# A four-layer image block on one core: y of two scan directions turned through DRAM, 37 pair tiles, two image buffers, and other rates between the streams

## The chip, the cores and the metric

The kernel runs on one NeuronCore of a Trainium2 chip. The metric is device time in microseconds (us) of one launch. Three runs of the kernel before gave 1276.49 us in the median (1266.28 to 1299.99).

## The reference

The input is 4 images (samples) of 96 channels with 32 x 32 = 1024 pixels. Four layers follow one another.

```python
# layer 0: bilinear form of a 3x3 box mean p over channel pairs
p = box3x3(group_norm(x)) / 9
x = x + einsum('nlod,nld->nlo', einsum('nlc,ocd->nlod', p, weight * mask), p) + bias
# layer 1: project, depthwise 3x3 + silu, four scan directions, gate, three convolutions, squeeze gate
xz = einsum('bchw,oc->bohw', group_norm(x), in_proj_w); xi, z = split(xz)
xi = silu(conv3x3_depthwise(xi))
xs = stack([xf, xf reversed, xt, xt reversed])       # xf: pixels by rows, xt: pixels by columns
y  = scan of each direction                          # dt, b, c projected from xs
ys = y1 + y2 + (y3 + y4 turned back to rows)         # 192 channels
u  = layer_norm(ys) * z
t  = conv1x1 -> conv3x3_depthwise (384 channels) -> conv1x1;  x = x + t + t * gate(t)
# layers 2 and 3, on tokens: linear attention, then a feed-forward with fp8 operands
t = t + attention(layer_norm(t));  t = t + ffn(layer_norm(t))
```

## The kernel before

All five engines run their own instruction list, and semaphores order them. Work on a sample is written as Python generators, one per layer and engine: `layer0(s)`, `layer1_in(s)`, `layer1_out(s)` and `layers23(s)`. Each `yield` carries the name of a stage, and `lay()` merges them: the main stream is layer 1 of sample s, and beside it go layers 2 and 3 of sample s - 1 and layer 0 of sample s + 1. After each step of the main stream, a side stream advances by the rate that its table (`L23_BESIDE`, `L0_BESIDE`) holds for the stage. All engines are merged by the same tables, so a rate sets the order on each of them. Every engine runs its list strictly in that order: an instruction that waits holds back all that stands behind it.

The stages of a sample are "in" (group norm, input projection), "conv" and "convb" (depthwise convolution of channels 0 to 127 and of the rest, nine taps each on VectorE), "proj" (x projection and the tables T_b and T_c), "dt" (16 chunks of 128 tokens), "hs" (chunk states), "wh" (y of directions 2 and 3, tokens by columns), "nat" (y of directions 0 and 1, tokens by rows), "ln", "c1", "c2" (27 taps on VectorE, L1062) and "se".

Layer 0 forms products of channel pairs: a tile of 128 pair products is brought by a DMA (L341, into one of five ring slots), multiplied on VectorE (L1044) with a row block of `rep`, and contracted on TensorE (L377) into `px` with four matmul passes. There are 39 such tiles to a sample. What they need comes first: VectorE sums the 3x3 box into `pooled` (L1028 to L1034), SP writes `pooled` to DRAM twice (L320), reads it back replicated into `rep` (L326, L329), and then starts the ring loads (L341).

In "wh", y of a chunk is made with channels on partitions: six matmuls (L480, L481) of two channel parts, and ScalarE copies every second chunk into `y34`, which turns columns into rows on the way (L780, L781). In "nat", y of a chunk is made with tokens on partitions, three matmuls (L498, L501, L502), and two more (L499, L500) with the identity turn the `y34` chunk and add it. ScalarE copies the sum to `YS` (L788). In both, `gram()` makes a 128 x 128 product per direction (L466), and VectorE masks it (L1102).

An image stays in `x0` until group norm of layer 1 has read it. ScalarE then copies it to `xa` (L693), which the end of layer 1 adds (L1215), and SP loads the next image into `x0` (`move`). After the last sample, its layers 2 and 3 run alone.

## Time and profile before

| | |
|---|---|
| median of three runs | 1276.49 us (1266.28 to 1299.99) |
| profiled execution: its own time / its span | 1281.7 us / 1279.9 us |
| busy: TensorE / VectorE / ScalarE / GpSimd | 69% / 54% / 26% / 9% of the span |
| mean granted clock of TensorE | 0.806 of full |
| start to the first l0_out (layer 0 of sample 0 alone) | 0 to 138.3 us |
| samples 0, 1, 2, 3 (one x update to the next) | 250.1, 292.5, 290.2, 233.5 us |
| layers 2 and 3 of sample 3 alone | about 75 us at the end |

In rows of windows the columns after the length are busy us with the instruction count of PE (TensorE's matmuls), PEld (its weight loads), DVE (VectorE), ACT (ScalarE) and POOL (GpSimd), then the granted clock of TensorE, the mean busy share of the DMA engines and GB/s. A clock of 1.00 is 2.4 GHz and 0.50 is 1.2 GHz; what lies between is a mix of both within the window. Timeline rows merge instructions of one line that follow one another ("x4"); a bracket gives idle time ahead of them and what ended it.

### The profile page before, as it was taken

The numbers are of one execution on the slowest core, as the hardware profiler recorded it, in microseconds if no ns is written. First come the engines' busy times: TensorE is split into PE (matmuls) and PEld (weight loads), VectorE is DVE, ScalarE is ACT, GpSimd is POOL, SyncE is SP. The second block draws the span as 40 slices with busy tenths as digits, with TensorE's granted clock in tenths as the row PEclk, the third lists the DMA queues.
The fourth block names the chain that finished last, engine by engine and source line by source line (L and its number), as shares of the span: only waits on it lengthen the run. The fifth ranks groups of instructions, "written<-read, shape, count | busy, mean of one in ns | idle before, by whom it ended". The sixth has DMA issues, their size and how long they took to land.

```text
span 1279.9 us, 9350 instructions
## 1 busy us (share of the span) xinstructions
...
## 2 busy tenths in 40 slices
...
GB/s 341 250 293 148 54 134 119 51 67 99 181 83 12 38 148 70 50 66 96 174 105 13 16 157 82 50 50 110 159 123 0 0 1 1 1 14 0 0 1 12
DMA packets 32190, 107.81 MB, mean 84 GB/s; under 512 B 5560, under 2 KB 6656, under 8 KB 32128
## 3 DMA queue, kind: packets, MB, share of 16 engines
...
## 4 chain that ended last, share of the span: by engine, by line
PE 50%; DVE 32%; ACT 8%; issue 5%; DMA 4%; SPq 0%; POOL 0%; ACTq 0%; DVEq 0%; POOLq 0%
PE px L377 13%; DVE arena L1062 11%; DVE ring L1044 4%; PE pb L437 4%; PE pb L480 3%; DMA ring<-pool_dram 3%; PE pa L466 2%; PE pc L578 2%; PE pb L481 2%; PE pc L603 2%; PE pb L502 1%; ACT arena L772 1%; PE pa L400 1%; PE pb L498 1%; DVE ln L1003 1%
## 5 line engine op out<-in xcount | busy, mean ns | idle before, releaser
L377 PE MATMUL px<-ring,wsym 128*96 128x512 f32 x624 | 317.3, 648 | 103.9 <-DVE ring L1044 103.9
L1044 DVE TENSOR_TENSOR ring<-rep,ring 128x1024 f32<-128x1024 f32 x156 | 193.2, 1253 | 37.3 <-DMA ring<-pool_dram 35.5
L377 PEld LDWEIGHTS px<-ring,wsym 128*96 128x96 f32 x624 | 102.0, 174 | 283.4 <-issue 162.9
L1062 DVE SCALAR_TENSOR_TENSOR arena<-arena,cols 128x1024 f32<-128x1024 f32 (+1 forms) x160 | 187.9, 1175 | 3.2
L1102 DVE TENSOR_TENSOR arena<-pa,k_tri 128x256 f32<-128x256 f32 x64 | 27.2, 425 | 164.8 <-PE pa L466 164.8
L1381 POOL TENSOR_TENSOR arena<-arena 128x384 f32<-128x384 f32 x64 | 72.6, 1141 | 126.2 <-ACT arena L762 126.2
L437 PE MATMUL pb<-w_dt,arena 128*128 128x384 f32 x128 | 59.8, 551 | 0.0
L559 PE MATMUL pa<-arena,w_c 128*96 128x512 f32 x48 | 33.6, 840 | 35.5 <-ACT arena L838 35.5
L838 ACT ACTIVATE arena<-arena,derived 128x1024 f32<-128x1024 f32 x12 | 14.9, 1240 | 158.8 <-DVE arena L1062 158.8
L613 PE MATMUL pc<-k_id,XN 128*96 128x128 f32 x64 | 22.5, 430 | 41.0 <-ACT XN L709 40.7
L709 ACT ACTIVATE XN<-XT,ln 128x96 f32<-128x96 f32 x128 | 47.5, 455 | 7.4 <-DVE ln L1016 7.3
L480 PE MATMUL pb<-arena 128*128 128x128 f32 (+1 forms) x256 | 44.1, 295 | 0.0
L772 ACT ACTIVATE arena<-pb 16x192 f32<-16x192 f32 x112 | 36.0, 321 | 30.9 <-PE pb L454 29.2
L622 PE MATMUL pc<-x,w1q 96*128 96x512 fp8e5 x48 | 20.1, 498 | 30.3 <-DVE x L1250 17.8
L1384 POOL MEMSET arena<- 128x3468 f32 x4 | 12.0, 2991 | 305.7 <-DVE stats L1176 305.7
L578 PE MATMUL pc<-XN 128*97 128x97 f32 x128 | 24.5, 351 | 19.8 <-ACT XN L709 19.8
L1376 POOL COPY arena<-arena 128x1024 f32<-128x1024 f32 (+1 forms) x8 | 15.8, 1969 | 236.1 <-DVE arena L1079 227.3
L454 PE MATMUL pb<-arena 128*32 128x192 f32 x224 | 28.1, 400 | 13.4 <-ACT arena L772 9.6
L1254 DVE TENSOR_SCALAR wide<-wide,derived 128x1024 f16<-128x1024 f16 x24 | 16.9, 704 | 36.6 <-ACT wide L875 36.0
L875 ACT ACTIVATE wide<-pc 128x512 f16<-128x512 f32 x48 | 26.1, 595 | 38.3 <-PE pc L622 38.2
L466 PE MATMUL pa<-arena 32*128 32x128 f32 x256 | 33.5, 340 | 2.5 <-DVE arena L1102 1.9
L762 ACT ACTIVATE arena<-pb 128x384 f32<-128x384 f32 x64 | 31.3, 490 | 13.4 <-PE pb L437 12.9
(228 smaller groups left out, 1264.3 us busy)
## 6 DMA issues: line engine op xcount, KB each, us to landing
ring<-pool_dram SPq DMA_DIRECT2D x156, 512.0 KB, 4.1
rep<-pool_dram SPq DMA_DIRECT2D x12, 512.0 KB, 5.7
pool_dram<-pooled SPq DMA_DIRECT2D x24, 128.0 KB, 2.4
...
```

The source lines that it names most:

```text
L377: last = mm(px[0:C, cs], wsym[:, t * C:(t + 1) * C], slot(n)[:, cs], start=(t == 0), stop=(t == NPAIR - 1), skip_group_check=True)
L437: mm(q[:, 0:2 * E], chunk(T_b, i % NCH), W["w_dt"][:, turn * 2 * E:(turn + 1) * 2 * E], start=True, stop=True).then_inc(ev["d_mm"], 1)
L466: last = mm(pa[:, b * HL:b * HL + CH], chunk(T_b[d, :], c), chunk(T_c[d, :], c), start=True, stop=True)
L480: mm(dst, VT[:, NCH + c, b, e], g[:, b, :], start=(b == 0), stop=False)
L559: last = mm(pa[0:C, h * HL:(h + 1) * HL], W["w_c3"][:, m * C:(m + 1) * C], c2_acc[m][:, h * HL:(h + 1) * HL], start=(m == 0), stop=(m == 2 ...
L578: mm(P23[0][0:C1, 0:C1], XN[:, c, :], XN[:, c, :], start=(c == 0), stop=(c == NCH - 1))\
L709: fn(XN[:, c, 0:C], XT[:, c, :], ACT.Identity, scale=ln_r[:, c:c + 1], bias=ln_nb[:, c:c + 1]).then_inc(ev["ln_n"], 1)
L762: fn(DLT[:, i % 4, :, :], pb[:, i % 2 * HL:i % 2 * HL + 2 * E].rearrange("p (d e) -> p d e", d=2), ACT.Exp, accum_out=dsum[:, i:i + 1]).th ...
L772: last = fn(HS[Q * d:Q * d + N, NCH - 2 - k if odd else k + 1, :], hp[Q * d:Q * d + N, :], ACT.Copy)
L1044: v.tensor_tensor(slot(n), row(rep, PAIRS[t][1]), slot(n), mul).then_inc(ev["pair_pp"], 1)
L1062: ins = v.scalar_tensor_tensor(img(acc), src, w, img(acc), mul, add)
L1381: g.tensor_tensor(VT[:, i, :, :], DLT[:, i % 4, :, :], XB[:, i, 0:E].rearrange("p (d e) -> p d e", d=1).broadcast_to([128, 2, E]), ALU.mul ...
```

## The change

Four things change together.

1. Pair tiles: 39 become 37. The three diagonal blocks take four tiles each and share one last tile of 96 rows, whose first factor is `pooled` itself. The weights are brought in pieces of 13, 12 and 12 tiles.
2. y of directions 2 and 3 is made like that of directions 0 and 1: tokens on partitions, three matmuls to a chunk. ScalarE copies each chunk to `Y34` and stores it from its own DMA queue into a DRAM buffer, by columns; after the eighth, a new stage "turn" begins, in which ScalarE waits for the stores and issues two loads that read the buffer back by rows into `Y34n`. The identity matmuls are gone, and VectorE now adds `Y34n` to the PSUM chunk while it writes `YS`, in place of ScalarE's copy.
3. Two image buffers: `x0[s % 2]`; the copy to `xa` is gone. An image is loaded as soon as the sample two before it has written its result (`l1_out`), the second one after the setup.
4. Both tables of rates are new, with rates for "turn".

```diff
+LAST = [(p, p // Q * Q + (p + Q // 2) % Q) for p in range(C)]
...
-    + [(DIAG[j][t], j) for j in range(3) for t in range(5)]
+    + [(DIAG[j][t], j) for j in range(3) for t in range(4)] + [(LAST, 4)]
...
-PCOLS = NPAIR * C // NPC
+PIECE = [0, 13, 25, NPAIR]
...
-L0_BESIDE = {"in": 0, "conv": 0.6, "convb": 0.6, "proj": 0, "dt": 0.3, "hs": 0.3, "wh": 0.4, "nat": 0.4, "ln": 0.5, "c1": 1, "c2": 0.75, "se": 0}
+L0_BESIDE = {"in": 0.75, "conv": 0.8, "convb": 0.5, "proj": 1.2, "dt": 0.35, "hs": 0.5, "wh": 0.3, "turn": 3, "nat": 0.3, "ln": 0.6, "c1": 1, "c2": 0.35, "se": 0}
...
             spread(0)
-            move(1)
-            for s in range(NB):
+            sp.wait_ge(ev["setup"], 1)
+            load(1)
+            for s in range(1, NB):
+                spread(s)
                 if s + 1 < NB:
-                    spread(s + 1)
-                if s + 2 < NB:
-                    move(s + 2)
+                    sp.wait_ge(ev["l1_out"], s)
+                    load(s + 1)
...
-                    mm(y, g[:, 0, :], VT[:, c, 0, :], start=True, stop=False)
-                    mm(y[:, 0:128], chunk(y34[0], c), KC["k_id"][:, :], start=False, stop=False, skip_group_check=True)
-                    mm(y[:, 128:E], chunk(y34[1], c), KC["k_id"][0:EB, 0:EB], start=False, stop=False, skip_group_check=True)
-                    mm(y, chunk(T_c[0:64, :], c), HS[0:64, c, :], start=False, stop=False)
-                    mm(y, g[:, 1, :], VT[:, c, 1, :], start=False, stop=True).then_inc(ev["w_y"], 1)
-                    yield "nat"
+                    mm(y, g[:, 0, :], VT[:, turn * NCH + c, 0, :], start=True, stop=False)
+                    mm(y, chunk(T_c[d, :], c), HS[d, c, :], start=False, stop=False)
+                    mm(y, g[:, 1, :], VT[:, turn * NCH + c, 1, :], start=False, stop=True).then_inc(ev["w_y"], 1)
+                    yield "wh" if turn else "nat"
+                    if q == NCH - 1:
+                        yield "turn"
...
+                def store(c):
+                    act.wait_ge(ev["w_o"], s * NCH + c + 1)
+                    to = y_dram.rearrange("(h w) e -> w h e", w=HW)
+                    act.dma_start(to[4 * c:4 * c + 4, :, :], Y34[:, c, :]).then_inc(ev["y_out"], 16)
...
+                    act.wait_ge(ev["w_y"], s * TURNS + c + 1)
+                    fn(Y34[:, c, :], pb[:, c % 2 * HL:c % 2 * HL + E], ACT.Copy).then_inc(ev["w_o"], 1)
+                    if c:
+                        store(c - 1)
                     yield "wh"
...
+                store(NCH - 1)
+                yield "turn"
+                act.wait_ge(ev["y_out"], (s + 1) * NCH * 16)
+                for h in range(2):
+                    part = y_dram[h * HL:(h + 1) * HL, :].rearrange("(c p) e -> p c e", p=CH)
+                    act.dma_start(Y34n[:, 4 * h:4 * h + 4, :], part).then_inc(ev["y_in"], 16)
...
+                def natural(c):
+                    dve.wait_ge(ev["w_y"], s * TURNS + NCH + c + 1)
+                    if c % 4 == 0:
+                        dve.wait_ge(ev["y_in"], s * 32 + 32)
+                    o = c % 2 * HL
+                    v.tensor_tensor(YS[:, c, :], pb[:, o:o + E], Y34n[:, c, :], add).then_inc(ev["n_o"], 1)
```

How the rates move instructions is shown at three places. The first is VectorE in the convolution of sample 1, around the end of the box sum of sample 2 (`pooled`). Taps are L1062 before and L1050 now, pair products (`ring<-rep,ring`) L1044 before and L1032 now, and L1079 and L1084 (L1067 and L1072 now) give xi. Before:

```order
L1034 TENSOR_TENSOR pooled<-rep 96x1024
L1062 SCALAR_TENSOR_TENSOR arena<-arena,cols 128x512
L1250 CAST x<-pc 96x512 x2
L1062 SCALAR_TENSOR_TENSOR arena<-arena,cols 128x512 x3
L1079 SCALAR_TENSOR_TENSOR arena<-arena,cols 128x1024
L1254 TENSOR_SCALAR wide<-wide,derived 128x1024
L1255 CAST wide<-wide 128x1024
L1084 SCALAR_TENSOR_TENSOR arena<-arena,cols 64x512 x2
```

And now:

```order
L1020 TENSOR_TENSOR pooled<-rep 96x1024
L1050 SCALAR_TENSOR_TENSOR arena<-arena,cols 128x1024 x2
L1233 COPY wide<-pc 97x512
L1048 TENSOR_SCALAR arena<-arena,cols 128x512
L1050 SCALAR_TENSOR_TENSOR arena<-arena,cols 128x512
L1032 TENSOR_TENSOR ring<-rep,ring 128x1024
L1050 SCALAR_TENSOR_TENSOR arena<-arena,cols 128x512 x2
L1236 TENSOR_TENSOR small<-pc,k_head 96x96
L1032 TENSOR_TENSOR ring<-rep,ring 128x1024
```

The first pair product of the next sample now stands five instructions behind `pooled`, among the taps of "convb", where before no pair product stood until "dt".

The second place is TensorE in sample 1 from the last chunk of columns into the chunks of rows; L464 is `gram()`, L485 to L487 make y, L375 is a pair tile, L600 turns the layer norm of the feed-forward in layer 3. Now:

```order
L487 MATMUL pb<-arena 128x192
L375 MATMUL px<-ring,wsym 96x512 x6
L464 MATMUL pa<-arena 128x128 x2
L485 MATMUL pb<-arena 128x192
L486 MATMUL pb<-arena 128x192
L487 MATMUL pb<-arena 128x192
L600 MATMUL pc<-k_id,XN 96x128 x8
```

Before, at the same place (L466 `gram()`, L480 and L481 y by columns, L498 to L502 y by rows):

```order
L481 MATMUL pb<-arena 64x128
L466 MATMUL pa<-arena 128x128 x2
L498 MATMUL pb<-arena 128x192
L499 MATMUL pb<-k_id,arena 128x128
L500 MATMUL pb<-k_id,arena 128x64
L501 MATMUL pb<-arena 128x192
L502 MATMUL pb<-arena 128x192
L377 MATMUL px<-ring,wsym 96x512 x2
```

Three pair tiles (x6) now stand between the two kinds of chunk, and a chunk of rows has three matmuls in place of five.

The third place is VectorE in "c2" of sample 1. Before, a pair product stood behind nearly every tap, 18 in all. Now:

```order
L1048 TENSOR_SCALAR arena<-arena,cols 128x1024
L1032 TENSOR_TENSOR ring<-rep,ring 128x1024
L1050 SCALAR_TENSOR_TENSOR arena<-arena,cols 128x1024 x3
L1032 TENSOR_TENSOR ring<-pooled,ring 96x1024
L1050 SCALAR_TENSOR_TENSOR arena<-arena,cols 128x1024 x3
L1038 SCALAR_TENSOR_TENSOR x<-px,cols,x 96x512 x2
L1050 SCALAR_TENSOR_TENSOR arena<-arena,cols 128x1024 x2
```

Two pair products are left there, and layer 0 of the next sample ends (L1038) within the first nine taps.

## Rows read from the trace of the kernel before

**Rows 1.** Which engines the chain that ended last runs on, page part 4.

```profile
PE 50%; DVE 32%; ACT 8%; issue 5%; DMA 4%; SPq 0%; POOL 0%; ACTq 0%; DVEq 0%; POOLq 0%
```

**Rows 2.** Windows of sample 1: us, busy us (count) per engine, PEclk, DMA.

```profile
388.40:413.00 24.60, 15.69 (x56) 9.93 (x56) 7.37 (x35) 11.32 (x24) 0.00 (x0) 0.71 0.06 16
413.00:446.30 33.30, 9.63 (x34) 6.31 (x34) 31.51 (x59) 8.93 (x20) 0.00 (x0) 0.50 0.10 24
446.30:470.60 24.30, 13.47 (x44) 6.30 (x44) 12.02 (x15) 8.17 (x12) 3.83 (x2) 0.64 0.61 194
470.60:508.00 37.40, 35.28 (x142) 19.15 (x142) 14.19 (x49) 18.42 (x70) 18.43 (x16) 0.92 0.22 71
508.00:530.70 22.70, 17.27 (x76) 4.95 (x74) 4.56 (x10) 11.52 (x36) 0.99 (x1) 0.70 0.13 37
530.70:561.00 30.30, 28.36 (x178) 17.31 (x176) 11.08 (x21) 7.54 (x17) 0.00 (x0) 1.00 0.17 60
561.00:587.50 26.50, 26.06 (x128) 16.65 (x128) 9.24 (x15) 4.68 (x13) 0.00 (x0) 1.00 0.24 76
...
613.70:671.20 57.50, 47.17 (x105) 16.46 (x104) 54.68 (x47) 4.91 (x5) 0.00 (x0) 1.00 0.44 146
```

**Rows 3.** Windows, one each in sample 0 (conv, convb) and sample 3.

```profile
149.60:178.00 28.40, 5.12 (x15) 1.84 (x13) 25.39 (x32) 7.25 (x11) 0.00 (x0) 0.67 0.08 18
...
971.10:997.20 26.10, 17.18 (x56) 10.43 (x56) 7.38 (x35) 11.32 (x24) 0.00 (x0) 0.66 0.00 0
...
1107.00:1145.00 38.00, 36.21 (x129) 25.89 (x128) 5.45 (x12) 5.33 (x14) 0.00 (x0) 0.56 0.04 12
```

**Rows 4.** Page part 5, groups: busy us, mean ns of one, idle time before.

```profile
L377 PE MATMUL px<-ring,wsym 128*96 128x512 f32 x624 | 317.3, 648 | 103.9 <-DVE ring L1044 103.9
L1044 DVE TENSOR_TENSOR ring<-rep,ring 128x1024 f32<-128x1024 f32 x156 | 193.2, 1253 | 37.3 <-DMA ring<-pool_dram 35.5
...
L1102 DVE TENSOR_TENSOR arena<-pa,k_tri 128x256 f32<-128x256 f32 x64 | 27.2, 425 | 164.8 <-PE pa L466 164.8
```

**Rows 5.** Timeline of PE in sample 1: start us, us, engine, line, instruction.

```profile
537.03 0.49 PE L466 MATMUL pa<-arena 32*128 32x128 f32 x4
...
539.44 0.49 PE L466 MATMUL pa<-arena 32*128 32x128 f32 x4
...
565.16 0.49 PE L466 MATMUL pa<-arena 32*128 32x128 f32 x4
...
566.01 0.38 PE L499 MATMUL pb<-k_id,arena 128*128 128x128 f32 x2
...
566.60 0.54 PE L501 MATMUL pb<-arena 64*128 64x192 f32 x2
...
567.59 0.49 PE L466 MATMUL pa<-arena 32*128 32x128 f32 x4
```

**Rows 6.** Timeline of DVE and SP, sample 1, the pooled image.

```profile
439.62 1.22 DVE L1034 TENSOR_TENSOR pooled<-rep 96x1024 f32<-96x1024 f32 x1
...
448.67 206.88 SPq L341 DMA_DIRECT2D ring<-pool_dram  x39
```

**Rows 7.** DMA issues by window and over the run: count, KB, us to landing.

```profile
ring<-pool_dram SPq DMA_DIRECT2D x1, 512.0 KB, 9.1
...
ring<-pool_dram SPq DMA_DIRECT2D x156, 512.0 KB, 4.1
...
pool_dram<-pooled SPq DMA_DIRECT2D x24, 128.0 KB, 2.4
...
x<-x_dram SPq DMA_DIRECT2D x1, 384.0 KB, 3.3
```

**Rows 8.** Timeline of ACT, one DMA issue.

```profile
576.47 0.37 ACTq L898 DMA_DIRECT2D out_dram<-xb  x1
```

**Rows 9.** Timeline of PE, two pair tiles of sample 1.

```profile
473.98 3.39 PE L377 MATMUL px<-ring,wsym 128*96 128x512 f32 x4 [1.18 <-DVE ring L1044]
...
483.70 1.88 PE L377 MATMUL px<-ring,wsym 128*96 128x512 f32 x4
```

More of the change, by code:

```diff
@@ L103, with hybrid_kernel @@
  b_tr b_x8 up up16 up8 dn dn16 fo res_out fin
- x_moved dve_a act_a dve_b act_b dve_c act_c""".split()
+ dve_a act_a dve_b act_b dve_c act_c""".split()
 OWN = {"act_a": 1, "act_b": 2, "act_c": 4, "dve_a": 8, "dve_b": 53, "dve_c": 30, "s_own": 11 * NT}
 PREPARE = 24
-L23_BESIDE = {"in": 3, "conv": 1, "convb": 0.5, "proj": 1.7, "dt": 1, "hs": 1, "wh": 0.8, "nat": 0.8, "ln": 0, "c1": 0, "c2": 0, "se": 0}
-L0_BESIDE = {"in": 0, "conv": 0.6, "convb": 0.6, "proj": 0, "dt": 0.3, "hs": 0.3, "wh": 0.4, "nat": 0.4, "ln": 0.5, "c1": 1, "c2": 0.75, "se": 0}
+L23_BESIDE = {"in": 1, "conv": 0.7, "convb": 0.5, "proj": 1.2, "dt": 1, "hs": 1.1, "wh": 0.9, "turn": 2, "nat": 0.9, "ln": 1, "c1": 1.5, "c2": 0, "se": 0}
+L0_BESIDE = {"in": 0.75, "conv": 0.8, "convb": 0.5, "proj": 1.2, "dt": 0.35, "hs": 0.5, "wh": 0.3, "turn": 3, "nat": 0.3, "ln": 0.6, "c1": 1, "c2": 0.35, "se": 0}
 SETUP = 16 * (len([n for n, _, _ in WEIGHTS if not n.startswith("pair")]) + len(CONSTS) - 1)
-def hybrid_kernel(nc, x_dram, out_dram, pool_dram, w, k):
+def hybrid_kernel(nc, x_dram, out_dram, pool_dram, y_dram, w, k):
     with ExitStack() as ctx:
@@ L228, in hybrid_kernel @@
         DLT = rows(18.5, 1.5).rearrange("p (i d e) -> p i d e", i=4, d=2)
-        y34 = [rows(20), rows(21, 1, EB)]
+        Y34, Y34n = (rows(i, 1.5).rearrange("p (c e) -> p c e", c=NCH) for i in (20, 21.5))
         YS = rows(23, 1.5).rearrange("p (c e) -> p c e", c=NCH)
@@ L471, in layer1_in @@
                 pe.wait_ge(ev["ds_red"], s + 1)
-                for c in range(NCH):
-                    gram(c + 1)
-                    if c >= 4:
-                        pe.wait_ge(ev["w_o"], s * 4 + c // 2 - 1)
-                    g, o = GM[:, c % 4, :, :], c // 2 % 2 * HL + c % 2 * CH
-                    for dst, e in ((pb[:, o:o + CH], slice(0, 128)), (pb[0:EB, o + 256:o + 256 + CH], slice(128, E))):
-                        for b in range(2):
-                            mm(dst, VT[:, NCH + c, b, e], g[:, b, :], start=(b == 0), stop=False)
-                        last = mm(dst, HS[64:128, c, e], chunk(T_c[64:128, :], c), start=False, stop=True)
-                    last.then_inc(ev["w_y"], 1)
-                    yield "wh"
@@ new lines, in layer1_in @@
+                        pe.wait_ge(ev["w_gm"], s * TURNS + TURNS)
+                    if q >= 2:
+                        done = q - 1
+                        pe.wait_ge(ev["w_o"], s * NCH + min(done, NCH))
+                        if done > NCH:
+                            pe.wait_ge(ev["n_o"], s * NCH + done - NCH)
+                    g, o = GM[:, q % 4, :, :], q % 2 * HL
+                    y = pb[:, o:o + E]
+                    mm(y, g[:, 0, :], VT[:, turn * NCH + c, 0, :], start=True, stop=False)
@@ L714, in layer0 @@
                 act.wait_ge(ev["x_in"], s * 16 + 16)
-                yield from group_norm("g0", s, x0[:, :], pooled[:, :], own_a)
+                yield from group_norm("g0", s, x0[s % 2][:, :], pooled[:, :], own_a)
                 for _ in range(5 + 2 + NPAIR + 1):
@@ L721, in layer1_in @@
                 own.start()
-                yield from group_norm("g1", s, x0[:, :], rows(21, 1, C), own)
+                yield from group_norm("g1", s, x0[s % 2][:, :], rows(21, 1, C), own)
                 act.wait_ge(ev["pad_zero"], s * 2 + 1)
@@ L1021, in layer0 @@
                 dve.wait_ge(ev["x_in"], s * 16 + 16)
-                yield from group_norm("g0", s, x0[:, :], p3[:, 1:1 + HW, 1:1 + HW], 1.0 / 9.0, own_a)
+                yield from group_norm("g0", s, x0[s % 2][:, :], p3[:, 1:1 + HW, 1:1 + HW], 1.0 / 9.0, own_a)
                 yield "layer0"
@@ L1040, in layer0 @@
                     n = s * NPAIR + t
-                    if s == 0 and t % (NPAIR // NPC) == 0:
-                        symmetric(t // (NPAIR // NPC))
+                    if s == 0 and t in PIECE:
+                        symmetric(PIECE.index(t))
                     dve.wait_ge(ev[f"ring{n % NRING}"], (n // NRING + 1) * 16)
-                    v.tensor_tensor(slot(n), row(rep, PAIRS[t][1]), slot(n), mul).then_inc(ev["pair_pp"], 1)
+                    k, first = len(PAIRS[t][0]), PAIRS[t][1]
+                    first = row(rep, first) if first < 4 else pooled[:, :]
+                    v.tensor_tensor(slot(n, k), first, slot(n, k), mul).then_inc(ev["pair_pp"], 1)
                     if s == 0 and t == PREPARE:
```

77 lines of the change are left out of this document (31 added, 46 removed).

## The prediction

> **What bounds the kernel now.** I read the chain of waits first: half of it is TensorE and a third VectorE [rows 1], so no single engine sets the time and each stage has to be read alone. The windows by stage come next. The reader is to see there which engine is full. In "conv" and "convb" VectorE works 31.5 of 33.3 us and TensorE a third of it; in "dt", "wh" and "nat" TensorE is nearly full; in "c2" VectorE works 54.7 of 57.5 us, with 47 instructions [rows 2], and of these only 27 are taps: 18 are pair products of 1.25 us [rows 4] and two write layer 0's result. "c2" is therefore a stage that pair products make longer, while TensorE needs their tiles nowhere in particular. In "in" and "proj" no engine is full [rows 2]; there one waits for another.
>
> **The change, part by part, for samples 1 and 2.** The sum is made against the profiled execution, 1281.7 us, which is 5.2 us above the median of the runs.
>
> *Where the pair products go.* Before: none in "convb" and "proj", 5 in "dt", 2 in "hs", 4 in "wh", 3 in "nat", 7 in "ln" and "c1", 18 in "c2". Now 10, 6, 5, 2, 5 (with "turn"), 7 and 2, from the order.
>
> *"c2".* Sixteen products less, at 1.25 us each [rows 4], are 20 us. 57.5 becomes 37.5: **-20**. TensorE then has little to do there, and ScalarE's part (4.9 us) is small [rows 2], so nothing else is late next but the taps.
>
> *"in".* Before, twelve steps of layers 2 and 3 stood in it and the first tap behind an attention product; now four do. Without them it took 11.3 us (sample 0: 138.3 to the first tap at 149.6 [rows 3]). Added is layer 0's first sum, which waits for the image: its load is issued at the end of the sample before and lands 3.3 us later [rows 7], with the issue some 4 us behind. So 11.3 + 4 = 15 in place of 24.6; the ends are 11 and 24.6.
>
> *"conv" and "convb".* VectorE's list has the same taps and norms, fewer casts and four pair products more: 32 us of work. New is a wait inside it. `pooled` ended at 440.84, and the first ring load was issued at 448.67 [rows 6] and took 9.1 us to land [rows 7], so the data is there 17 us after `pooled`. Before, the first product stood 32 us behind it and nobody noticed. Now two full taps, a copy and two half taps stand between, some 4.6 us (a tap of "c2" is 1.1 us on the mean, (54.7 - 20 x 1.25) / 27, a full one more, and a half one less), so VectorE, and with it every tap behind, waits **12.4 us**. The DMA train (two copies out, `rep`, five ring slots) is not changed, so I take this as measured. 33.3 becomes 45.
>
> *"proj".* xi and a product take 4 us, two further products that TensorE's list puts ahead of the projection 5 us, then the projection 10, T_c 3.3, the last of four tiles ahead of "dt" 4: 26.5 in place of 24.3. These three stages together: 82.2 to 87, **+4.8**. What is got for it is ten products done early.
>
> *"dt", "hs".* "dt" gets one tile more (1.88 us [rows 9]) and loses some 3 us of attention on TensorE, and starts with a warm engine: 37.4 to 35, **-2.4**. "hs" is a chain of short matmuls and copies, and tiles add to it in full: two more tiles at 1.9 and part of an attention step: **+4**.
>
> *"wh".* A chunk took 2.41 us (539.44 - 537.03 [rows 5]). A chunk of rows took 2.43 (567.59 - 565.16), of which the two identity matmuls were 0.59 (566.60 - 566.01), so the new form of both kinds takes 1.84. Eight times 0.57 is 4.6, two tiles less 3.8: with 1 us lost to norms of layer 3 on VectorE, 30.3 to 22, **-8.3**.
>
> *"turn", "nat".* Eight times 0.59 is 4.7 less; two tiles (3.8) and 2.3 us of layer 3 more: about **+2** with a little waiting. VectorE's new adds have no row; the nearest is the mask, 0.425 us for 256 columns from PSUM [rows 4], for 192 columns I take 0.4 (0.25 to 0.55); 32 of them, 13 us in all, lie beside TensorE's chunks of 1.84 us, and cost nothing while VectorE keeps up.
>
> *The way through DRAM.* Copy 0.4, issue 0.37 [rows 8], the last store 2.4 (like the stores of `pooled` [rows 7]), two issues 0.74, the load 3.3 at least: 7.2 us. In samples 1 and 2 ScalarE's list has eight layer norm copies ahead of the loads, which bring it to about 9. Behind the last column chunk TensorE has three tiles, two chunks, a transposition step: 5.6 + 3.7 + 1.5 = 10.8 us before it needs the first add. Covered; without cover it would cost its 9 us. The upper end is a load that queues like a ring load, 9.1 [rows 7]: 15 us, 4 of them open.
>
> *"ln", "c1".* Layer 3's end moves in: **+1**. Sum for samples 1 and 2: 4.8 - 2.4 + 4 - 8.3 + 2 + 1 - 20 = **-19 each**.
>
> **Sample 0** has no layers 2 and 3 beside it, so its early stages only lose: "in" +4.5 (layer 0's group norm inserted), the wait 13 behind `pooled` (its window of 28.4 us [rows 3] becomes 41), seven products and a tile ahead of the projection +10.5, together **+28**; then "dt" +1.5, "hs" +3.7, "wh" -7, "nat" -2, "c2" -20: **+4**.
>
> **Sample 3** has no pair tiles. "in" 26.1 [rows 3] to 14, -12; sixteen chunks 0.58 shorter, -9; T_c no longer behind feed-forward steps, -3; the DRAM trip, with only 8 us beside it, +2; layer 3 in "ln" +2: **-20**.
>
> **Start.** Two tiles less at 4 x 0.5 us (317.3 over 156 tiles [rows 4]): **-4**. The copy to `xa`, on ScalarE, lies beside VectorE's wait for the group norm and is in the "in" terms. The alone-running end is not touched.
>
> Sum: -4 + 4 - 19 - 19 - 20 = -58, so 1223.7 by the profiled execution and 1218.5 by the median. I say **1222**, 4.3% faster.
>
> **Rivals.** A measurement of this kernel tells some 2% from no change (the three runs spread more): below 1251 is faster, above 1302 slower.
>
> *A, TensorE stays at 1.2 GHz, the slower side.* Ten tiles move from "c2", where the granted clock was 1.00, to stages where it was 0.50 and 0.64 [rows 2]. A tile took 3.39 us after idle time and 1.88 a little later [rows 9]. If the clock does not rise before "dt", ten tiles cost 15 us more, the projection 4, the first chunks 3: 22 in three samples, and 12 in sample 3, whose "nat" had 0.56 without tiles [rows 3]. 1222 + 78 = 1300, above the time before; it decides where the clock is still low when the projection starts. Against it: in "c2" the same tiles, also set between taps, ran at 1.00. The Trainium skill, "TensorE: Matmul & The Clock Gate", Part 1, says that the throttled level is the default and activity lifts it; by that rule the new 12 us wait would add to this case, and the rise from 0.50 to 0.92 between "convb" and "dt" agrees with it. Chance 0.08.
>
> *B, attention in the wrong place.* Layer 3's attention, five round trips between TensorE, ScalarE and VectorE, moves from "dt" into "hs" and "wh". ScalarE is a link of "hs" (11.5 of 22.7 us [rows 2]); each trip held up by 1.6 us is 8 us in three samples: 1246. Chance 0.16.
>
> *C, the trip is not covered.* Ring loads run beside it, and a ring load behind others took 9.1 us against 4.1 in the median [rows 7]. Five us more in each sample: 1242. The Trainium skill, "DMA: Bandwidth & Descriptors", section on queues, rings and completion order, has each engine alternate between the queues packet by packet; by that rule rows of 768 bytes get a smaller share than ring rows of 4 KB, and the trip would be longest in "turn", as here. No run here shows it yet. Chance 0.12.
>
> *D, more is gained.* Sample 3's scan at 1.00 instead of 0.56 gives 15, the projection at full clock 3 in each: 1195. Chance 0.12.
>
> *E, the terms in "in" do not come* (the group norm still waits for layer 2's steps) and B or C comes with it: 1260 to 1285. Chance 0.10.
>
> The forecast itself, 1204 to 1242: 0.42. The range **1192 to 1262** takes in B, C and D. Faster 0.74, same 0.19, slower 0.07.
>
> **What would show it.** "c2" of 37 to 39 us with VectorE full; in "convb" an idle stretch of 12 us on VectorE that ends with a ring DMA; xi of sample 0 some 20 us later than before; chunks of 1.84 us; no wait of TensorE for VectorE's first add above 2 us; the clock in "proj" above 0.6. It is wrong if the wait in "convb" is much longer than 17 - 4.6, if "hs" grows by more than 6, or if sample 1 is not 15 to 25 us shorter.

## The result

The changed kernel took **1315.38 us** in the median (four runs, 1310.42 to 1340.88) against 1273.76 us before: a ratio of **1.033**, with an interval of 1.024 to 1.043. It is slower, and the forecast was 1222 us. The profiled execution took 1310.69 us (span 1308.9, mean clock 0.792). Some executions of a kernel fall into a slower state, so ratios are formed from the fast runs alone, each against runs of the kernel before that were taken beside it (1273.76 us in the median here, 1281 to 1284 in the experiments), and need not be those of two medians.

| us | before | after | difference | forecast |
|---|---|---|---|---|
| start to the first l0_out | 138.3 | 141.8 | +3.5 | -4 |
| sample 0 | 250.1 | 262.9 | +12.8 | +4 |
| sample 1 | 292.5 | 306.7 | +14.3 | -19 |
| sample 2 | 290.2 | 304.0 | +13.8 | -19 |
| sample 3 | 233.5 | 217.4 | -16.1 | -20 |

The chain of waits of the changed kernel, page part 4 (before: [rows 1]):

```profile
PE 45%; DVE 33%; DMA 9%; ACT 7%; issue 4%; SPq 1%; POOL 0%; DVEq 0%; ACTq 0%; POOLq 0%
```

The share of DMA on the chain went from 4% to 9%, while TensorE lost 5 points: waits for transfers have come onto the path. Windows of sample 1, in the stages of [rows 2] ("in", "conv" with "convb", "proj", "dt", "hs", "wh", "turn" with "nat", "ln" with "c1", "c2"):

```profile
404.70:419.30 14.60, 8.33 (x22) 4.93 (x23) 6.32 (x29) 4.67 (x9) 0.00 (x0) 0.51 0.08 27
419.30:470.90 51.60, 20.86 (x57) 9.94 (x56) 31.78 (x42) 11.08 (x23) 0.00 (x0) 0.67 0.42 128
470.90:495.60 24.70, 21.82 (x64) 9.55 (x63) 21.22 (x36) 4.78 (x7) 5.89 (x2) 1.00 0.44 152
495.60:546.30 50.70, 37.75 (x137) 17.15 (x135) 21.60 (x40) 21.70 (x75) 16.96 (x15) 0.90 0.23 79
546.30:567.00 20.70, 17.07 (x104) 7.68 (x104) 5.11 (x7) 11.90 (x38) 0.99 (x1) 0.92 0.25 82
567.00:590.10 23.10, 21.87 (x111) 13.09 (x110) 10.02 (x38) 3.11 (x11) 0.00 (x0) 1.00 0.25 75
590.10:625.30 35.20, 29.01 (x112) 14.28 (x110) 14.31 (x26) 6.56 (x15) 0.00 (x0) 0.90 0.34 116
625.30:661.20 35.90, 20.89 (x76) 10.96 (x77) 22.70 (x47) 6.34 (x11) 4.10 (x2) 0.71 0.18 58
661.20:701.80 40.60, 21.54 (x41) 7.38 (x39) 36.48 (x31) 4.90 (x4) 0.00 (x0) 0.76 0.02 8
```

Read the third number of busy time (DVE) beside the length. In the second row VectorE works 31.8 us, as forecast, in a stage of 51.6. What it waits for, on its timeline:

```profile
426.33 0.17 DVE L998 TENSOR_TENSOR ln<-ln 128x8 f32<-128x8 f32 x1 [4.98 <-ACT ln L689]
...
459.52 1.22 DVE L1032 TENSOR_TENSOR ring<-rep,ring 128x1024 f32<-128x1024 f32 x1 [13.90 <-DMA ring<-pool_dram]
```

The second wait is the one forecast at 12.4 us. The first was not forecast: ScalarE copies the projected image into its padded frames before the norm that VectorE waits for. 31.8 + 13.9 + 5.0 is 50.7 of the 51.6 us.

In the fourth row, "dt", TensorE works 37.8 us in a stage of 50.7, where before it worked 35.3 in 37.4 [rows 2]. What it waits for there (us, times, the longest):

```profile
PE px L375 <- DVE ring L1032: 11.3, 4, 3.5
```

Before, the same wait was 1.2 us. The products that TensorE waits for stand behind feed-forward steps on VectorE's list, and two of these steps wait 11.5 us together for ScalarE.

Behind the last column chunk, ScalarE's copy, the tiles of "turn", VectorE's first add and what follows it, from the timeline:

```profile
590.34 0.33 ACT L768 ACTIVATE arena<-pb 128x192 f32<-128x192 f32 x1 [3.53 <-PE pb L487]
591.29 5.39 PE L375 MATMUL px<-ring,wsym 128*96 128x512 f32 x12 [0.98 <-DVE ring L1032]
...
600.93 0.59 PE L487 MATMUL pb<-arena 128*128 128x192 f32 x2
...
603.21 0.36 DVE L1104 TENSOR_TENSOR arena<-pb,arena 128x192 f32<-128x192 f32 x1 [2.77 <-DMA arena<-y_dram]
...
604.68 1.21 DVE L1032 TENSOR_TENSOR ring<-rep,ring 128x1024 f32<-128x1024 f32 x1
605.94 3.73 PE L375 MATMUL px<-ring,wsym 128*96 128x512 f32 x4 [4.42 <-DVE ring L1032]
```

The trip from the copy's end (590.67) to the add took 12.5 us, not 9. The work that was to cover it, three pair tiles and two chunks, ran from 591.29 to 601.52. TensorE's next work is a fourth pair tile, whose product stands behind the waiting add and two casts on VectorE's list; it idles 4.42 us, and the tile then takes 3.73 us instead of 1.88, at a granted clock of 0.50, which is 1.2 GHz (605.9 to 609.7). The groups of DMA issues, page part 6, show the loads of y beside what [rows 7] showed:

```profile
ring<-pool_dram SPq DMA_DIRECT2D x144, 512.0 KB, 4.3
...
arena<-y_dram ACTq DMA_DIRECT2D x8, 384.0 KB, 5.3
```

In "ln" the end of layer 3's feed-forward now holds TensorE back:

```profile
634.62 1.41 DVE L1256 CAST wide<-wide 128x1024 fp8e5<-128x1024 f16 x1
...
636.09 2.10 PE L615 MATMUL pc<-w2q,wide 128*128 128x96 fp8e5 x24 [11.21 <-DVE wide L1256]
```

### The profile page after: what moved, and what is told of

The parts are those of the page before. It is cut to its first block, busy times and chain, and to the rows that moved or that the text cites. A ratio compares the mean times of both kernels' runs of the same rounds, so it can differ in the third digit from the quotient of the medians.

```text
span 1308.9 us, 8643 instructions
## 1 busy us (share of the span) xinstructions
PE 834.1 (64%) x2891; PEld 398.5 (30%) x2891; DVE 706.2 (54%) x1231; ACT 315.6 (24%) x788; POOL 127.6 (10%) x99
## 4 chain that ended last, share of the span: by engine, by line
PE 45%; DVE 33%; DMA 9%; ACT 7%; issue 4%; SPq 1%; POOL 0%; DVEq 0%; ACTq 0%; POOLq 0%
PE px L375 15%; DVE arena L1050 11%; DVE ring L1032 5%; DMA ring<-pool_dram 4%; PE pb L435 3%; PE pb L487 2%; PE pb L486 2%; PE pb L485 2%; PE pa L464 2%; PE pa L398 2%; DMA arena<-y_dram 1%; ACT arena L756 1%; PE pb L398 1%; PE pc L590 1%; PE pc L565 1%
## 5 line engine op out<-in xcount | busy, mean ns | idle before, releaser
L375 PE MATMUL px<-ring,wsym 128*96 128x512 f32 (+1 forms) x592 | 310.0, 666 | 202.0 <-DVE ring L1032 201.7
L1032 DVE TENSOR_TENSOR ring<-rep,ring 128x1024 f32<-128x1024 f32 x144 | 184.7, 1306 | 77.6 <-DMA ring<-pool_dram 77.0
L375 PEld LDWEIGHTS px<-ring,wsym 128*96 128x96 f32 (+1 forms) x592 | 99.3, 179 | 364.1 <-DVE ring L1032 189.6
L1050 DVE SCALAR_TENSOR_TENSOR arena<-arena,cols 128x1024 f32<-128x1024 f32 (+1 forms) x160 | 188.3, 1177 | 4.7
L546 PE MATMUL pa<-arena,w_c 128*96 128x512 f32 x48 | 44.4, 1080 | 83.4 <-ACT arena L827 83.4
L1377 POOL COPY arena<-arena 128x1024 f32<-128x1024 f32 (+1 forms) x8 | 21.9, 2744 | 261.2 <-DVE arena L1067 256.5
L546 PEld LDWEIGHTS pa<-arena,w_c 128*96 128x96 f32 x48 | 11.5, 270 | 113.3 <-ACT arena L827 99.6
L756 ACT ACTIVATE arena<-pb 16x192 f32<-16x192 f32 x112 | 35.8, 320 | 21.9 <-PE pb L452 20.4
L485 PE MATMUL pb<-arena 128*128 128x192 f32 x128 | 39.9, 396 | 1.6 <-DVE arena L1104 1.6
L487 PE MATMUL pb<-arena 128*128 128x192 f32 x128 | 40.8, 403 | 0.0
L486 PE MATMUL pb<-arena 64*128 64x192 f32 x128 | 40.4, 398 | 0.0
L738 ACT ACTIVATE arena<-pa 128x192 f32<-128x192 f32 x64 | 21.1, 330 | 74.4 <-PE pa L429 74.4
L615 PE MATMUL pc<-w2q,wide 128*128 128x96 fp8e5 x192 | 14.1, 252 | 38.5 <-DVE wide L1256 38.5
L1255 DVE TENSOR_SCALAR wide<-wide,derived 128x1024 f16<-128x1024 f16 x24 | 19.2, 801 | 33.8 <-ACT wide L864 33.3
```

Source lines behind the costliest of these rows:

```text
L375: last = mm(px[0:C, cs], wsym[0:k, t * C:(t + 1) * C], slot(n)[0:k, cs], start=(t == 0), stop=(t == NPAIR - 1), skip_group_check=True)
L485: mm(y, g[:, 0, :], VT[:, turn * NCH + c, 0, :], start=True, stop=False)
L486: mm(y, chunk(T_c[d, :], c), HS[d, c, :], start=False, stop=False)
L487: mm(y, g[:, 1, :], VT[:, turn * NCH + c, 1, :], start=False, stop=True).then_inc(ev["w_y"], 1)
L546: last = mm(pa[0:C, h * HL:(h + 1) * HL], W["w_c3"][:, m * C:(m + 1) * C], c2_acc[m][:, h * HL:(h + 1) * HL], start=(m == 0), stop=(m == 2 ...
L756: last = fn(HS[Q * d:Q * d + N, NCH - 2 - k if odd else k + 1, :], hp[Q * d:Q * d + N, :], ACT.Copy)
```

## The experiments

Theory 1: the new tables cost the time by where they put steps of layers 2 and 3 (in "dt", "nat", "ln"). Theory 2: the trip through DRAM is exposed. Theory 3: the wait of VectorE in "convb" is paid in full and more. The next table gives sample 1 of each profiled execution, cut where VectorE starts the first tap, xi, the first mask, ends the ninth mask, and starts the first tap of "c2". "Rest" is "turn", "nat", "ln" and "c1"; "c2" here includes "se".

| sample 1, us | in | conv, convb | proj, dt, hs | wh | rest | c2 | all |
|---|---|---|---|---|---|---|---|
| before | 24.6 | 32.0 | 86.3 | 27.5 | 55.0 | 67.1 | 292.5 |
| after | 14.6 | 50.4 | 98.0 | 21.6 | 72.0 | 50.2 | 306.7 |
| e2 new tables only | 13.8 | 52.9 | 97.3 | 24.3 | 59.3 | 52.7 | 300.3 |
| e3 products later | 14.5 | 31.4 | 94.5 | 25.3 | 68.9 | 53.7 | 288.3 |
| e5 no trip | 14.6 | 49.3 | 96.1 | 21.6 | 70.4 | 49.7 | 301.6 |
| e6 both moved | 27.7 | 29.9 | 98.1 | 21.8 | 61.3 | 53.9 | 292.9 |
| e7 turn cover | 28.9 | 29.9 | 98.4 | 21.8 | 64.6 | 52.5 | 296.1 |
| e8 y alone | 26.1 | 32.0 | 85.8 | 28.3 | 62.5 | 66.6 | 301.1 |
| e9 tiles, buffers | 26.1 | 32.0 | 85.8 | 27.5 | 55.0 | 65.2 | 291.6 |
| e10 old y, new tables | 14.2 | 31.4 | 94.2 | 29.6 | 63.0 | 55.7 | 288.1 |
| e11 old y, layer 0 as before | 12.8 | 35.3 | 80.0 | 31.3 | 62.1 | 65.1 | 286.6 |
| e12 pooled early | 18.9 | 37.2 | 99.8 | 21.6 | 72.0 | 50.2 | 299.8 |

**e1, the changed kernel with the old tables.**

```diff
-L23_BESIDE, L0_BESIDE of the change
+L23_BESIDE, L0_BESIDE of before, "turn": 0
```

> The changed kernel (37 tiles, two image buffers, y through DRAM) with the two rate tables of the kernel before ('turn' at 0 in both). Theory 1 (the new tables cost the time: steps of layers 2 and 3 in dt and ln, first pair products in convb): dt, ln and convb go back to about 37, 16 and 17 us per sample, and the time falls to about 1265 us, at or under the kernel before. Theory 2 (the trip through DRAM costs the time, with nothing left beside it): turn and nat stay 8 us or more longer than before in every sample, and now lack cover too, so the time is 1300 us or more. If both hold in part, 1275 to 1295.

Measured: 1289.12 us, ratio 1.006 (1.003 to 1.009). With the old tables 2.8 of the 3.3 points are gone; the rest of the change is a small loss by itself, not a gain.

**e2, the kernel before with the new tables.** In its table of layer 0, "in" is 0 and "conv" 1.134; "turn" is dropped.

> The kernel before (39 tiles, one image buffer, y as it was) with the new rate tables alone; 'turn' does not exist there, and the three steps of layer 0 in 'in' are put into conv, since the image buffer is not free yet. Theory 1: nearly the whole loss comes with the tables, 1310 us or more, dt about 50 us in samples 1 and 2. Theory 2: the tables cost little or even gain, 1255 to 1280 us. The wait for the first ring load in convb should be there under both, some 10 us in three samples.

Measured: 1320.12 us, ratio 1.034 (1.027 to 1.041). The tables alone cost what the whole change does, and the wait in "convb" (14.2, 15.4 and 14.5 us) is there with the old y and 39 tiles. Theory 1 or 3, then; the next run separates them.

**e3, no product in "convb".**

```diff
-"convb": 0.5, "c2": 0.35
+"convb": 0, "c2": 0.5
```

> The changed kernel with one change of its tables: layer 0 takes no step in convb (its four go to c2), so that its first product comes in proj, after the ring load has landed. Theory 3 (the 14 us wait of VectorE in convb is paid in full in samples 0 to 2): convb loses 10 to 14 us, c2 grows by 4 to 6, and the time falls by 20 to 30 us to about 1290. Theory 1 or 2 without it: what the wait held back is late elsewhere, and the time stays within 8 us of 1315.

Measured: 1282.73 us, ratio 0.9975 (0.994 to 1.002). Four products moved, and the whole loss is gone: samples 0, 1 and 2 of the profiled execution are 5.4, 18.4 and 19.2 us shorter than in the changed kernel. (Sample 3 is 15.6 longer with the same program; see e14.) Windows of sample 1, "conv" with "convb", then "proj", "dt" and "hs":

```profile
413.90:445.20 31.30, 11.22 (x42) 6.93 (x40) 25.92 (x36) 9.95 (x21) 0.00 (x0) 0.69 0.22 62
445.20:539.80 94.60, 76.29 (x298) 35.35 (x298) 44.00 (x85) 39.36 (x119) 24.04 (x18) 0.87 0.39 122
```

The convolution lost 19 us, what the wait of 13.9 and four products of 1.25 us come to. Of what stands behind it, "wh" and "c2" grew by 3.7 and 3.5 us, the others fell.

**e12, the pooled image earlier, the products left in "convb".**

```diff
-"in": 0.75, "conv": 0.8
+"in": 1.75, "conv": 0.36
```

> The changed kernel with four more steps of layer 0 in 'in' (seven instead of three; conv gets three instead of seven), so that the pooled image is on its way to DRAM earlier, while the four products stay in convb. Theory 3 (VectorE waits in convb for the first ring load, and everything behind it on VectorE's queue with it): the wait of 13.9 us falls to under 5 in samples 1 and 2, and the ratio from 1.033 to about 1.01. Rival (convb is too full for products with or without the wait): what the wait loses, the products keep, and the ratio stays at 1.025 or more.

Measured: 1304.3 us, ratio 1.011 (1.001 to 1.021). The wait halved:

```profile
442.76 1.22 DVE L1032 TENSOR_TENSOR ring<-rep,ring 128x1024 f32<-128x1024 f32 x1 [7.04 <-DMA ring<-pool_dram]
```

7.04 us is more than the 5 expected. By the ratios, half the wait gave back two thirds of the loss. The profiled executions are the better measure: sample 1 is 6.9 us shorter, which is what the wait lost (13.90 - 7.04), and samples 0 and 2 are 6.3 and 4.7 shorter; sample 3, with the same program, is 16.0 longer (see e14). Theory 3 holds by two independent edits.

**e6, products later, and layers 2 and 3 back in their old places.** e3 with the old `L23_BESIDE`.

> The changed kernel with no step of layer 0 in convb (as the run before) and, besides, the old table for layers 2 and 3 (12 steps in 'in', none in turn, ln and c1). Theory 1 (steps of layers 2 and 3 that stand beside dt, nat and ln cost there more than the 10 us that they free in 'in'): against the run with products later, dt falls by 8 us, nat and ln by 10 to 15, 'in' grows by 10, in samples 1 and 2, so the ratio falls from 0.997 to about 0.98. Rival (their place is worth nothing, the ring wait was the whole loss): the ratio stays within 0.99 and 1.005.

Measured: 1293.78 us, ratio 1.010 (1.006 to 1.013): slower than e3. Theory 1 falls. Windows of sample 1, "in", then "proj" to "hs", then "ln" with "c1":

```profile
397.20:424.90 27.70, 17.29 (x60) 10.61 (x60) 8.77 (x36) 11.79 (x27) 0.00 (x0) 0.68 0.04 15
454.80:553.00 98.20, 75.53 (x300) 33.82 (x300) 43.16 (x85) 39.55 (x119) 25.62 (x18) 0.91 0.36 112
609.00:636.10 27.10, 15.87 (x44) 6.88 (x45) 17.81 (x41) 4.51 (x7) 3.94 (x2) 0.81 0.28 95
```

"ln" with "c1" is 9 us shorter without layer 3's end (27.1 against 36.3 in e3), but "in" is 13 longer, and "proj" to "hs" is not shorter with layer 2's feed-forward in "proj" instead of "dt" (98.2 against 94.6 in e3; TensorE waits 16.0 us there for pair products, 17.8 in e3). The new place of layers 2 and 3 is a gain, of 4.6 and 8.2 us in samples 1 and 2 (e3 against e6).

**e5, the trip through DRAM left out.** The stores and loads are gone; VectorE adds `Y34` in its own order.

```diff
-act.dma_start(to[4 * c:4 * c + 4, :, :], Y34[:, c, :])
-act.dma_start(Y34n[:, 4 * h:4 * h + 4, :], part)
-dve.wait_ge(ev["y_in"], s * 32 + 32)
+dve.wait_ge(ev["w_o"], s * NCH + NCH)
-v.tensor_tensor(YS[:, c, :], pb[:, o:o + E], Y34n[:, c, :], add)
+v.tensor_tensor(YS[:, c, :], pb[:, o:o + E], Y34[:, c, :], add)
```

> The changed kernel with its stores of y to DRAM and its loads back left out; VectorE adds the tokens in the order that they have (so the tokens of two directions are added in the wrong order), and waits only for ScalarE's last copy. Same instructions on TensorE and VectorE. Theory 2 (the trip is exposed in turn and nat): turn and nat fall by 7 to 9 us in every sample, and the time by 25 to 35 us, to about 1285. Theory 1: the round trip is mostly beside pair tiles, and the time falls by under 12 us.

Measured: 1291.02 us, ratio 1.009 (1.005 to 1.013): 2.4 points less than the changed kernel, and 23 us between the profiled executions (1308.9 and 1285.9). By sample, 5.1, 5.1, -0.8 and 13.8 us; so not 8 in each, as expected. "Turn" and "nat" of sample 3 with the 6 us behind them, without a pair tile beside them, in the changed kernel:

```profile
1129.10:1168.40 39.30, 30.81 (x95) 16.71 (x94) 11.71 (x35) 6.77 (x16) 0.00 (x0) 0.59 0.09 29
```

and in e5:

```profile
1119.90:1145.50 25.60, 19.17 (x95) 11.32 (x94) 11.48 (x35) 6.44 (x15) 0.00 (x0) 0.96 0.01 2
```

The same matmuls (x95 records) take 30.8 us instead of 19.2. The waiting itself is only 2 us of the 13.7 (39.30 - 30.81 against 25.60 - 19.17); the rest is TensorE's clock, 0.59 against 0.96. Here the clock did not fall because TensorE waited for the trip: in the changed kernel a pair of matmuls that takes 0.59 us at 2.4 GHz takes 1.01 from 1136.35 on, and TensorE's only wait for the add ends at 1139.66:

```profile
1135.11 0.59 PE L485 MATMUL pb<-arena 128*128 128x192 f32 x2
...
1136.35 1.01 PE L487 MATMUL pb<-arena 128*128 128x192 f32 x2
...
1139.66 0.98 PE L485 MATMUL pb<-arena 128*128 128x192 f32 x2 [1.58 <-DVE arena L1104]
```

From 1129.1 to 1137.0 it had worked 7.64 of 7.90 us. In the kernel before, too, the clock of this place was 0.56, with TensorE busy for 36.2 of 38.0 us [rows 3, the last row]. So of the 23 us some 12 are a clock level whose cause stays open; that they belong to the trip is not shown.

**e8, the new y alone, on the kernel before.**

```diff
+part 2 of the change, on the kernel before; "turn": 0 in both tables
```

> The kernel before with the new form of y alone (tokens on partitions, the trip through DRAM, VectorE's adds), 39 tiles, one image buffer, old tables with nothing in turn. The prediction's terms (wh shorter by 8, turn and nat longer by 2, per sample): ratio 0.98. Theory 2 (the trip is paid almost whole, 8 us per sample, where nothing stands beside it): the two cancel, ratio 1.00 to 1.01.

Measured: 1297.59 us, ratio 1.016 (1.010 to 1.022). Timeline of sample 0:

```profile
275.04 0.36 DVE L1110 TENSOR_TENSOR arena<-pb,arena 128x192 f32<-128x192 f32 x1 [5.44 <-DMA arena<-y_dram]
...
275.54 0.98 PE L487 MATMUL pb<-arena 128*128 128x192 f32 x2 [4.43 <-DVE arena L1110]
...
278.19 3.62 PE L377 MATMUL px<-ring,wsym 128*96 128x512 f32 x4
...
284.38 0.49 PE L466 MATMUL pa<-arena 32*128 32x128 f32 x4
...
286.36 0.49 PE L466 MATMUL pa<-arena 32*128 32x128 f32 x4
```

TensorE waits 4.43 us for the add, and the next matmuls take 0.98 us (0.59 later) and the tile 3.62 (1.96). A chunk takes 1.98 us once warm, 0.45 less than before [rows 5], where 1.84 was forecast. In sample 0 "wh" is 4.3 us shorter and "nat" with "ln" 7 longer. In sample 1 "wh" is not shorter (28.3 against 27.5), though TensorE works 24.4 us there instead of 25.9: it waits 3.3 us instead of 1.1 for pair products, and its clock is 0.94 instead of 1.00.

**e9, 37 tiles and two buffers alone.**

```diff
+parts 1 and 3 of the change, on the kernel before
```

> The kernel before with 37 tiles instead of 39 and two image buffers, y as before, old tables. If the tiles are worth what VectorE's product takes in c2 (2.5 us for two, in samples 0 to 2) and 4 us at the start: ratio 0.990. If nothing hangs on them: 1.000. The buffers alone move no work and should give at most 1 us per sample.

Measured: 1283.58 us, ratio 1.0005 (0.998 to 1.003). "c2" falls by about 2 us, as expected; the start ends at 143.0 us instead of 138.2 and eats that.

**e7, e6 with seven tiles in "turn".**

```diff
-"turn": 3
+"turn": 7
```

> The run above with seven instead of three pair tiles of layer 0 beside the trip through DRAM (stage turn), four fewer in c2. Theory 2 (TensorE runs out of work during the trip): turn and nat stay as long, or grow by under 2 us, and c2 falls by 6 to 9 us in samples 0 to 2, 15 to 25 us less than the run above. Rival (the tiles in turn wait for VectorE's products, which start from an empty ring there): turn grows by as much as c2 falls, and the time stays within 6 us.

Measured: 1303.73 us, ratio 1.019 (1.014 to 1.024): worse than e6, as neither reading expected. No add of samples 0 to 2 waits for the trip any more (2.0 to 3.9 us in e6), so the cover works, but it costs more than it saves: the rest grew by 3.3 us, "c2" fell by 1.4. The seventh of the seven products in "turn" waits for its ring load:

```profile
589.23 1.23 DVE L1032 TENSOR_TENSOR ring<-rep,ring 128x1024 f32<-128x1024 f32 x1 [2.72 <-DMA ring<-pool_dram]
```

**e10 and e11, the old y with 37 tiles, two buffers and the new table for layers 2 and 3.**

```diff
+e9 with the new L23_BESIDE, without "turn"  (e10 and e11)
+L0_BESIDE of e3, without "turn"; "c2": 0.6  (e10 alone)
```

> 37 tiles and two image buffers, y as in the kernel before, the tables of the run with products later (no step of layer 0 in convb; what stood in turn goes to nat, ln and c2). If the trip and the ring wait are the two losses and the new places of the steps of layers 2 and 3 a gain: nat and ln 7 to 9 us shorter than in the run with products later, ratio about 0.98, faster than both kernels. If the pair tiles cost in proj and dt what they free in c2, and the place of layers 2 and 3 gave its gain only with the new y: 0.995 to 1.00.

> The run above with the old table for layer 0 (its first steps in conv, 17 products in c2). Theory 4 (a pair tile is worth the same 1 to 1.2 us in every stage, because TensorE or VectorE bounds each): c2 is some 7 us longer, proj and dt some 8 us shorter, and the ratio stays within 0.005 of the run above. Prediction's step (TensorE is idle in proj, so tiles are free there): slower than the run above by 7 us in each of three samples, 0.015 higher.

Measured: e10 **1255.35 us, ratio 0.983** (0.973 to 0.992), under both kernels; e11 1275.76 us, 0.9955 (0.9935 to 0.998). Against e3, which differs by the form of y and by the steps of "turn", sample 1 of e10 is no shorter (288.1 against 288.3), although 7 to 9 us were expected from "nat" and "ln"; the difference lies in sample 0 (251.6 against 257.5) and in sample 3 (208.8 against 233.0). "Proj" to "hs" of sample 1, in e10:

```profile
440.30:534.50 94.20, 76.21 (x298) 35.32 (x298) 43.98 (x84) 39.27 (x119) 24.03 (x18) 0.87 0.39 122
```

and in e11:

```profile
437.30:517.30 80.00, 62.38 (x262) 30.48 (x262) 35.09 (x76) 39.73 (x121) 22.44 (x18) 0.86 0.34 110
```

Nine tiles more (36 matmuls) are 13.8 us of TensorE and 14.2 us of time, 1.58 us each. "c2" has seven fewer and is 9.4 us shorter, 1.34 each. Samples 0 to 2 together take 826.2 us in e10 and 823.4 in e11: theory 4 holds there, and the difference of the two ratios lies in sample 3, where both have the same program. Its "wh" and "nat" in e10:

```profile
1065.80:1086.50 20.70, 20.15 (x138) 14.94 (x138) 6.96 (x30) 3.63 (x10) 0.00 (x0) 1.00 0.00 1
1086.50:1113.40 26.90, 23.20 (x132) 16.00 (x131) 8.28 (x25) 8.96 (x24) 0.00 (x0) 1.00 0.01 2
```

and in e11:

```profile
1063.40:1099.20 35.80, 35.19 (x136) 25.32 (x137) 7.09 (x30) 3.64 (x11) 0.00 (x0) 0.51 0.00 1
1099.20:1134.10 34.90, 31.74 (x134) 22.13 (x132) 8.25 (x25) 8.70 (x23) 0.00 (x0) 0.70 0.01 2
```

23 us by the clock alone: 1.00, which is 2.4 GHz, against a mix with 1.2 GHz. What decides the level there stays open. It also enters what e10 gains on e3 in sample 3, as "wh" ran at 0.51 there in e3.

**e14, the second image loaded later.**

```diff
+sp.wait_ge(ev["l0_out"], 2)
 load(1)
```

> The changed kernel with the load of the second image held until layer 0 of the first sample is done (it is not wanted before). The changed kernel's first sample ends layer 0 at 141.8 us, where the kernel before has 138.2. If the image load slows the last ring load: 137 to 139. If the last ring load is slow by its own shape (96 rows from three runs): 141 to 142.

Measured, one run: 1328.07 us. Sample 3 took 233.4 us instead of 217.4, with the same program. Its "wh" in the changed kernel:

```profile
1111.80:1129.10 17.30, 16.73 (x94) 11.13 (x94) 6.95 (x30) 2.90 (x10) 0.00 (x0) 1.00 0.10 30
```

and in e14:

```profile
1114.30:1144.60 30.30, 29.71 (x94) 19.24 (x94) 7.08 (x31) 3.12 (x11) 0.00 (x0) 0.51 0.06 17
```

e3 and e12 show the lower level there too (30.2 and 30.3 us). The start ends at 140.8 us, near the upper expectation. The last product still waits 4.67 us, while the DMA engines carry this load alone, in the stretch 128 to 137 us:

```profile
DMA  2221121121212121121210100000000000000000
GB/s 91 73 55 55 73 73 36 55 91 55 73 55 91 55 91 73 55 109 55 91 73 36 73 18 36 0 0 0 0 0 0 0 0 0 0 0 0 0 0 0
```

**e15, e10 with the last ring load in three.**

```diff
-sp.dma_start(slot(m, 96), pool_rows(Q // 2, [2 * Q * L, 3], [L, Q]))
+for j in range(3):
+    sp.dma_start(slot(m)[Q * j:Q * j + Q, :], pool_rows(Q // 2 + 2 * Q * j, [L, Q]))
```

> The run with y as in the kernel before and the new tables, with the last pair tile's ring load (96 rows, three runs of 32) as three loads of 32 rows. Theory 5 (one load whose outer dimension is 3 runs on few DMA engines, so it lands late: 41 GB/s at one to two tenths DMA share in the run with the image load held): layer 0 of the first sample ends at 138 to 139.5 instead of 143.2, VectorE's wait of 4.7 us there falls under 1.5, and the ratio falls from 0.983 to about 0.977. Rival (a last load is late whatever its form, because its slot comes free late): 142 to 143.5, ratio 0.983.

Measured: 1263.17 us in the median, **ratio 0.976** (0.970 to 0.981). The ratio stands for the two lower of four runs, 1246.09 and 1254.81 us; the others took 1271.52 and 1273.68, and the profiled one of these, 1271.52, has "wh" of sample 3 at 0.51 (35.9 us), as e11 has. So how much of the step from 0.983 to 0.976 the load gives is not shown by the ratio. The start ends at 139.0 us, 4.2 us sooner than in e10. The last product of sample 0, layer 0:

```profile
133.99 1.22 DVE L1040 TENSOR_TENSOR ring<-pooled,ring 96x1024 f32<-96x1024 f32 x1 [0.18 <-DMA ring<-pool_dram]
```

The wait is gone (5.26 us in e10), so the form of the load was the cause. The Trainium skill, "DMA: Bandwidth & Descriptors", section on why a DMA increments its semaphore by 16, says that such a DMA uses the largest number of engines up to 16 that divides the slowest dimension on both sides. For 3 and 96 that is 3 engines; the share of one to two tenths in e14 agrees (3 of 16 is 0.19).

**e16, the stores of y in four; e17, e3 with both splits.**

```diff
-act.dma_start(to[4 * c:4 * c + 4, :, :], Y34[:, c, :])
+for i in range(4):
+    act.dma_start(to[4 * c + i, :, :], Y34[HW * i:HW * i + HW, c, :])
```

> The changed kernel with each store of a column chunk of y (128 tokens, outer dimension 4) as four stores of 32 tokens. Theory 5: a store lands in 2.4 instead of 3.7 to 3.9 us, the first add comes 1 to 1.5 us sooner after the last copy, and the time falls by 4 to 8 us, ratio about 1.028. Rival (ScalarE's three more issues of 0.37 us per chunk, beside chunks of 1.98 us, hold its copies and norms): wh, or the trip, longer by 2 us or more in each sample, ratio 1.04.

> The run with products later (y through DRAM) with both splits. If the trip's price lies in the landing of its transfers: ratio from 0.9975 to about 0.985, level with the run that has y as before. If it lies in the order of the work behind the trip (VectorE's add ahead of products on its queue): 0.99 to 1.00, and y through DRAM stays the slower form.

Measured: e16 1338.06 us in the median and 1323.24 at the lowest, without a ratio; it is not faster than the changed kernel. A store lands in 1.6 us, yet "turn" to "c1" is 74.2 us in sample 1 against 72.0: the trip takes 14.8 us from the last copy to the add instead of 12.5, as ScalarE issues stores for 3.7 us around and behind that copy, and its layer norm copies and the loads come later by that. e17: 1278.11 us, ratio 0.9994 (0.996 to 1.003), level with e3 although its start is 5 us shorter. So the price of the trip is not the form of its stores. By the ratios y through DRAM stays the slower form, 0.999 against 0.976 in e15; but the profiled executions of e17 and e15, both with "wh" of sample 3 at 0.51, are 1276.0 and 1269.7 us, only 6.3 us apart.

## Why the prediction was wrong, step by step

Sample 1 by the forecast's own terms, measured in the windows of [rows 2] and those above:

| | forecast | measured |
|---|---|---|
| "in" | -9.6 | -10.0 |
| "conv", "convb" | +11.7 | **+18.3** |
| "proj" | +2.2 | +0.4 |
| "dt" | -2.4 | **+13.3** |
| "hs" | +4 | -2.0 |
| "wh" | -8.3 | -7.2 |
| "turn", "nat" | +2 | **+8.7** |
| "ln", "c1" | +1 | **+9.7** |
| "c2" | -20 | -16.9 |

The forecast's three terms for "in", "conv" and "proj" add to 86.5 us, not to the 87 of its sum.

*"in".* The number came, its reason did not: no wait of VectorE there ends with the image's load. Layer 0's sum and layer norm steps stand on VectorE's list ahead of layer 1's group norm and hold it up (408.58 to 412.66).

*"conv" and "convb".* The mechanism was right, the size not: the wait was 13.9 us for 12.4, and a second one of 5.0 us for ScalarE, whose copies the forecast had not followed, came on top. The graver step was to accept the growth of that stage for "ten products done early". e3 shows that four of them, done later, cost 3.5 us in "c2", and that doing them early cost 19.

*"dt" and "hs" (and "proj").* The forecast counted tiles in "proj" as filling idle TensorE time, and "dt" as gaining from them. Together these three were to grow by 3.8 us and grew by 11.7. e10 against e11 gives the price of a tile there, 1.58 us, nearly all of it TensorE's busy time; in the changed kernel, too, TensorE's busy time in the three stages grew by 10.6 us of the 11.7. Inside "dt" the 13.3 us are mostly the 11.3 us of waits for pair products, which the forecast did not have. Moving the feed-forward steps ahead of these products is no cure: in e6 they stand in "proj", and the three stages together are not shorter. What the stages would take with no feed-forward in them, no run shows.

*"turn" and "nat".* "Covered" was the step that failed. The trip took 12.5 us for 9, and the term that was mis-sized is the load: it landed after 6.8 us for 3.3. The cover ran, and ended 1.7 us before the add. What the forecast had not seen is the next tile, whose product stands behind the add and two casts on VectorE's list: it made 1.7 us open into 4.42 us of idle time and a tile at half clock. That is rival C, which had 0.12 and 5 us per sample; e5 gives 5.1, 5.1, -0.8 and 13.8, the last mostly by the clock. The page named there, "DMA: Bandwidth & Descriptors" of the Trainium skill, section on queues, rings and completion order, has an engine alternate between queues. The trace agrees so far as the loads of y land after 6.8 us beside ring loads (sample 1) and 3.5 us without (sample 3).

*"ln" and "c1".* The +1 was mis-sized: TensorE's wait of 11.21 us for layer 3's casts. It is the price of the gain in "in", and e6 shows that the pair is still worth having.

*"wh" and "c2".* Right in kind; a chunk took 1.98 us for 1.84, and VectorE waits 3.27 us in "c2" for the last tile.

*Start.* Two tiles less were to save 4 us. Fewer tiles saved at most 1.4 us (138.2 before, 136.8 in e17, where the last load is split), and the last load, with its outer dimension of 3, added 4 (e15).

*Sample 3.* Forecast -20, measured -16, and the size was luck: the same program took 233.0 to 233.4 us in e3, e12 and e14, as long as before (233.5), because "wh" ran at 0.51 there. "In" gave 13 us and "proj" to "hs" 7, as forecast in kind; the trip's 2 us were 13.8 (e5), mostly the clock.

*Rivals A and B* did not come: the clock in "proj" was 1.00, not 0.50, and "hs" fell. The slower side came by a price that the forecast had, the ring wait, paid for ten products of which the four early ones returned 3.5 us, and by four terms put too low: the tiles in "dt", the trip, layer 3's end in "ln" and the start.
